# A gated attention and feed-forward block on one core: context loaded in tiles, Wq and Wk handled one by one, new queue orders

## The chip, the cores and the metric

The kernel runs on one core of a Trainium2 chip. The core has five engines that run side by side: TensorE (PE in the profile) multiplies, VectorE (DVE) and ScalarE (ACT) work on tiles, GpSimd (POOL) does small and elementwise work, SyncE (SP) here only issues transfers. The metric is the device time of one execution in microseconds (us).

## The reference

Four batches of 512 rows. Per batch, with `x` (512 x 512) and a context `ctx` (512 x 256):

```python
query, key = ctx @ Wq.T + bq, ctx @ Wk.T + bk             # 512 x 128 each
attention  = softmax(query @ key.T)                        # 512 x 512, rows
x = x + tanh(g_xattn) * (layernorm(x) @ attention.T)
o = (layernorm(x) @ weight) * scale                        # weight is 512 x 512
o = o * tanh(|o|) / |o|, then its row norm clipped to 0.99 # |o| is the row norm
x = x + tanh(g_ffn) * o
```

All in float32, with the output compared in that precision.

## The kernel before

A batch is worked on in row tiles of 128, so there are 4 x 4 = 16 row tiles (b, l). Nothing loops at run time: each engine has its own list of steps, written out by hand (L198-L284 for SP's queue, L350-L445 for POOL, L557-L712 for ACT, L861-L1060 for DVE, L1176-L1246 for PE), and an engine does its list strictly in order. A step waits on semaphores for what it needs; a step that waits holds all that stands behind it on the same engine.

Front of the program. SP issues the loads of the context of batch 0 as one transfer (`load_ctx`, L160), of four tiles of x, of two more contexts and of the weight. ACT's queue issues Wq, Wk, the biases and the gates (L557-L562). PE runs ten products of a zeroed tile (`keep_busy`, L1069), then turns the context of batch 0 (`turn_ctx`, L1073, eight 128 x 128 transpositions in two groups j = 0, 1), and Wq and Wk together (`turn_weights_qk`, L1165), runs two more zero products, and starts the projections (`project`, L1084). ACT copies group 0 of the turned context (`copy_ct`, L462) and the turned weights in one piece (`copy_wqk`, L543); DVE copies group 1 (`copy_ct2`, L726) after the statistics of the first x tile (`stats_x`, `moments_x`, L749-L755). For batches 0 and 1 query, key and energy are plain float32 products; for batches 2 and 3 every operand is split into a high and a low part and each product is three matmuls (`split_product`, L1064).

Then, for every batch: `energy` (L1103), the row maximum on DVE (`row_max`), `exp` on ACT, the reciprocal (`row_inv`), and the attention in two float16 parts, `p_hi` on ACT and `p_lo` on DVE. The normalised x is made on POOL (`norm_x`) and split in two parts by `x_hi` (ACT) and `x_lo` (DVE). Both pairs are turned by transfers that SP issues (`turn_p`, `turn_x`) into `pt` and `xt`. `attend` (L1123) multiplies them, 12 matmuls per row tile; `add_attention` (DVE, L761) reads its bank and frees it for the attend after the next. The second layernorm goes through `stats_y`, `rstd_y`, `norm_z`, `z_hi`, `z_lo` and `turn_z` into `ffn` (L1146), again 12 matmuls; only the last row tile is turned on PE (`turn_z(3, 3)`, L1139). Behind an ffn come `square` (ACT, row norms), `norm_o` (POOL, for two row tiles together, except the last two), `clamp_v`, `invert_v`, `tanh_o`, `factor_o` and `final` (DVE, L815), and the store. ffn number n reuses the bank of number n - 3 and so waits for `final` of it (L1159):

```python
elif n > 2:
    pe.wait_ge(final_done, n - 2)
```

`weights_max` (DVE, L828, 2,048 columns) needs all four `scale_weights` (POOL, L321), and `weights_hi` and `weights_lo` make the two parts of the weight that the first ffn needs.

Of the kernel before, what the change touches and what calls it, by code (L numbers as in the profile page):

```python
# [11 lines left out]
ACT = mybir.ActivationFunctionType  # L12
# [14 lines left out]
def gated_block(nc, x, ctx, g_xattn, g_ffn, wq, bq, wk, bk, w, scale, out):  # L27
    P = 128
# [9 lines left out]
    with ExitStack() as stack:  # L38
# [89 lines left out]
        w_turn_bank = ffn_ps[0]  # L128
        w_max_bank = ffn_ps[2]

        wqk_in, bias_in, gates_in, w_in, scale_in = sems("wqk_in bias_in gates_in w_in scale_in")
        ctx_in = [sem(f"ctx_in{b}") for b in range(B)]
        x_in = [[sem(f"x_in{b}{l}") for l in range(T)] for b in range(B)]
# [25 lines left out]
        def _(sp):  # L159
            def load_ctx(b):  # L160
                sp.dma_start(ctx_rows[:, b, :, :], ctx[b].rearrange("(t p) c -> p t c", p=P)).then_inc(ctx_in[b], 16)

# [35 lines left out]
            load_ctx(0)  # L198
            load_x(0, 0)
            load_x(0, 1)  # L200
            load_x(0, 2)
            load_x(0, 3)
            load_ctx(1)
            load_ctx(2)
            load_weights()
# [5 lines left out]
            load_x(1, 2)  # L211
            turn_p(0, 1)
            turn_p(0, 2)
            turn_p(0, 3)
            load_x(1, 3)
# [3 lines left out]
            load_x(2, 2)  # L219
            turn_x(0, 3)  # L220
            load_x(2, 3)
            turn_p(1, 0)
            turn_x(1, 0)
            turn_p(1, 1)
            turn_p(1, 2)
            turn_p(1, 3)
            load_ctx(3)
            turn_x(1, 1)
            load_x(3, 0)
            load_x(3, 1)  # L230
            turn_z(0, 0)
            turn_z(0, 1)
            load_x(3, 2)
            turn_x(1, 2)
            turn_p(2, 0)
            turn_x(1, 3)
            turn_p(2, 1)
            turn_z(0, 2)
# [4 lines left out]
            store(0, 0)  # L243
            turn_x(2, 1)
            load_x(3, 3)
            turn_z(1, 0)
            store(0, 1)
            turn_z(1, 1)
            turn_x(2, 2)
            store(0, 2)  # L250
            turn_x(2, 3)
            turn_z(1, 2)
            turn_p(3, 0)
            turn_z(1, 3)
            turn_x(3, 0)
            turn_p(3, 1)
            turn_p(3, 2)
            turn_p(3, 3)
            store(0, 3)
            turn_z(2, 0)  # L260
            store(1, 0)
            store(1, 1)
            turn_x(3, 1)
            turn_x(3, 2)
            turn_z(2, 1)
            store(1, 2)
            store(1, 3)
            turn_z(2, 2)
            turn_z(2, 3)
            turn_x(3, 3)  # L270
            store(2, 0)
            turn_z(3, 0)
            turn_z(3, 1)
            turn_z(3, 2)
# [12 lines left out]
        def _(pool):  # L287
# [73 lines left out]
            rstd_x(0, 2)  # L361
            norm_x(0, 2)
            rstd_x(0, 3)
            scale_weights(0)
            scale_weights(1)
            scale_weights(2)
            scale_weights(3)
            mean_x(1, 0)
            mean_x(1, 1)
            norm_x(0, 3)  # L370
            rstd_x(1, 0)
# [899 lines left out]
```

## Time and profile before

| what | us |
|---|---|
| median of 3 runs | 130.82 (130.06 to 131.76) |
| the profiled execution | 130.24 |
| its span, first to last instruction | 128.2 |
| PE, DVE, ACT, POOL busy in the span | 118.5, 103.3, 82.5, 79.4 |

The rest of the profiled execution's time, 130.24 - 128.2 = 2.04 us, lies around the span. A group of rows names line, engine, operation, the tile that is written and read, the shape and the count; "idle before" is what the engine stood still before the instruction, with what released it. PE's records overlap: a matmul of 512 columns is shown with 379 ns, but the next one starts some 0.22 us after it, so on PE starts are to be compared.

### The profile page before, as it was taken

To read this page: it belongs to the slowest core of one execution; us is meant where nothing else is said; L and a number is where in the kernel's file an instruction comes from. 1 tells how busy PE (TensorE), PEld (TensorE's weight loads), DVE (VectorE), ACT (ScalarE), POOL (GpSimd) and SP (SyncE) were. 2 spreads that over 40 slices of the span, in tenths; PEclk is the share of its full clock that TensorE was granted. 3 is DMA by queue.
4 is the path that set the end of the run, shared out by engine and by line. 5 is a ranking of instruction groups with operands and counts; after the bars stand their busy time and mean duration, and the time that the engine had idled before them with its cause. 6 is when DMAs were issued, how large, how long until landed. Compare 5 with 4: busy or idle time off the path is not lost.

```text
span 128.2 us, 1986 instructions
## 1 busy us (share of the span) xinstructions
PE 118.5 (92%) x517; PEld 57.9 (45%) x517; DVE 103.3 (81%) x241; ACT 82.5 (64%) x206; POOL 79.4 (62%) x149
## 2 busy tenths in 40 slices
PE   6989998999999889999999999999999999999920
PEld 2444453564644445745544444444444444445400
DVE  0069889999999967997999799779999487491962
ACT  0453799899999958969968959917444323423330
POOL 2056879562059762689899789988876566215110
PEclk9999999999999999999999999999999999999995
DMA  2989999799999985898898969998996845772062
GB/s 55 337 235 376 337 229 228 155 211 167 278 229 208 242 245 88 124 199 167 152 212 213 236 151 196 130 240 203 278 175 202 154 92 128 151 215 84 16 229 82
DMA packets 58042, 24.51 MB, mean 191 GB/s; under 512 B 50864, under 2 KB 53424, under 8 KB 58032
## 3 DMA queue, kind: packets, MB, share of 16 engines
q1 hardware_dynamic: 57024, 23.99, 83.8%
q10 hardware_dynamic: 1008, 0.40, 1.4%
q8 instruction: 4, 0.07, 0.2%
q14 instruction: 6, 0.05, 0.1%
HBM read 7.87 MB, written 4.19 MB: 94 GB/s over the span
## 4 chain that ended last, share of the span: by engine, by line
PE 58%; DVE 14%; DMA 4%; ACT 4%; SPq 3%; issue 2%; POOL 1%; POOLq 0%; DVEq 0%
PE ffn_ps L1065 10%; PE ffn_ps L1067 10%; PE ffn_ps L1066 10%; PE pv_ps L1065 8%; PE pv_ps L1066 7%; PE pv_ps L1067 7%; DVE p_parts L746 5%; DMA xt<-x_parts 4%; SPq L181 3%; DVE neg_max L738 2%; DVE w_max L830 2%; ACT probs L475 2%; PE front_ps L1067 1%; PE front_ps L1065 1%; PE front_ps L1066 1%
## 5 line engine op out<-in xcount | busy, mean ns | idle before, releaser
L1065 PE MATMUL pv_ps<-pt,xt 128*128 128x512 f16 x64 | 24.3, 379 | 1.3 <-DMA pt<-p_parts 0.7
L1066 PE MATMUL pv_ps<-pt,xt 128*128 128x512 f16 x64 | 24.3, 379 | 0.0
L1067 PE MATMUL pv_ps<-pt,xt 128*128 128x512 f16 x64 | 24.3, 379 | 0.0
L1065 PE MATMUL ffn_ps<-w_hi,zt 128*128 128x512 f16 x60 | 22.8, 379 | 0.0
L1066 PE MATMUL ffn_ps<-w_hi,zt 128*128 128x512 f16 x60 | 22.7, 379 | 0.0
L1067 PE MATMUL ffn_ps<-w_lo,zt 128*128 128x512 f16 x60 | 22.7, 379 | 0.0
L527 ACT ACTIVATE wqk_full<-ffn_ps,f_unit 128x512 bf16<-128x512 f32 x15 | 10.2, 681 | 11.8 <-PE ffn_ps L1067 11.8
L520 ACT ACTIVATE z_parts<-zn 128x512 f16<-128x512 f32 x15 | 9.4, 626 | 12.9 <-POOL zn L342 12.9
L318 POOL TENSOR_SCALAR xn<-x_rows,x_nm,x_rstd 128x512 f32<-128x512 f32 x16 | 13.8, 861 | 4.6 <-DVE x_parts L759 3.9
L342 POOL TENSOR_SCALAR zn<-y_rows,y_nm,y_rstd 128x512 f32<-128x512 f32 x16 | 15.3, 954 | 1.7 <-issue 1.5
L785 DVE TENSOR_TENSOR z_parts<-zn,z_parts 128x512 f16<-128x512 f32 x15 | 11.1, 748 | 3.5 <-ACT z_parts L520 3.3
L746 DVE SCALAR_TENSOR_TENSOR p_parts<-probs,p_factor,p_parts 128x512 f16<-128x512 f32 x16 | 13.2, 822 | 0.5 <-ACT p_parts L486 0.5
L509 ACT ACTIVATE x_parts<-xn 128x512 f16<-128x512 f32 x16 | 9.8, 619 | 3.9 <-POOL xn L318 3.9
L348 POOL TENSOR_TENSOR norm<-sq_sum,half 128x2 f32<-128x2 f32 (+1 forms) x9 | 6.4, 713 | 9.2 <-ACT wqk_full L527 9.2
L759 DVE TENSOR_TENSOR x_parts<-xn,x_parts 128x512 f16<-128x512 f32 x16 | 11.5, 716 | 0.5 <-ACT x_parts L509 0.5
L768 DVE SCALAR_TENSOR_TENSOR y_rows<-pv_ps,y_gate,x_rows 128x512 f32<-128x512 f32 x16 | 11.7, 738 | 0.0
L486 ACT ACTIVATE p_parts<-probs,p_factor 128x512 f16<-128x512 f32 x16 | 11.4, 716 | 0.1
L818 DVE SCALAR_TENSOR_TENSOR y_rows<-ffn_ps,f_all,y_rows 128x512 f32<-128x512 f32 x15 | 10.9, 741 | 0.0
L773 DVE BATCH_NORM_STATS2 y_bn<-y_rows 128x6 f32<-128x512 f32 x16 | 10.9, 681 | 0.0
L1065 PEld LDWEIGHTS pv_ps<-pt,xt 128*128 128x128 f16 x64 | 6.2, 98 | 10.1 <-issue 2.3
L307 POOL TENSOR_TENSOR x_rstd<-x_ve,minus_half 128x1 f32<-128x1 f32 x16 | 10.1, 634 | 1.0
L475 ACT ACTIVATE probs<-front_ps,neg_max 128x512 f32<-128x512 f32 x14 | 9.5, 678 | 1.6 <-DVE neg_max L738 1.4
(130 smaller groups left out, 233.6 us busy)
## 6 DMA issues: line engine op xcount, KB each, us to landing
x_rows<-in_x SPq DMA_DIRECT2D x16, 256.0 KB, 4.8
out<-y_rows SPq DMA_DIRECT2D x15, 256.0 KB, 2.3
ctx_rows<-in_ctx SPq DMA_DIRECT2D x4, 512.0 KB, 6.7
ws_rows<-in_L_ffn_weight SPq DMA_DIRECT2D x1, 1024.0 KB, 11.5
scale_all<-in_L_ffn_scale SPq DMA_DIRECT2D x1, 256.0 KB, 11.6
xt<-x_parts SPq DMA_TRANSPOSE x16, 3.7
pt<-p_parts SPq DMA_TRANSPOSE x16, 3.2
zt<-z_parts SPq DMA_TRANSPOSE x15, 3.2
```

Source lines behind the costliest of these rows:

```text
L318: pool.tensor_scalar(xn[:, l % 2, :], x_rows[:, b, l, :], x_nm[:, b, l:l + 1], x_rstd[:, b, l:l + 1], ALU.add, ALU.mult).then_inc(xn_done, 1)
L342: pool.tensor_scalar(zn[:, l % 2, :], y_rows[b % 2][:, l, :], y_nm[:, b, l:l + 1], y_rstd[:, b, l:l + 1], ALU.add, ALU.mult).then_inc(zn_d ...
L475: act.activation(probs[:, m, :], energy_bank(b, m)[:, :], ACT.Exp, bias=neg_max[:, b, m:m + 1], accum_out=exp_sum[:, b, m:m + 1]).then_inc ...
L486: act.activation(p_parts[:, m, 0, :], probs[:, m, :], ACT.Copy, scale=p_factor[:, b, m:m + 1]).then_inc(p_hi_done, 1)
L746: dve.scalar_tensor_tensor(out=p_parts[:, m, 1, :], in0=probs[:, m, :], scalar=p_factor[:, b, m:m + 1], in1=p_parts[:, m, 0, :], op0=ALU.m ...
L759: dve.tensor_tensor(x_parts[:, l, 1, :], xn[:, l % 2, :], x_parts[:, l, 0, :], ALU.subtract).then_inc(x_lo_done, 1)
L768: dve.scalar_tensor_tensor(out=y_rows[b % 2][:, l, :], in0=pv_ps[n % 2][:, :], scalar=y_gate[:, 0:1], in1=x_rows[:, b, l, :], op0=ALU.mult ...
L773: dve.bn_stats(y_bn[:, b, l, :], y_rows[b % 2][:, l, :]).then_inc(y_bn_done, 1)
L785: dve.tensor_tensor(z_parts[:, l, 1, :], zn[:, l % 2, :], z_parts[:, l, 0, :], ALU.subtract).then_inc(z_lo_done, 1)
L1065: pe.matmul(dst, lhs_hi, rhs_hi, start=start, stop=False)
L1066: pe.matmul(dst, lhs_lo, rhs_hi, start=False, stop=False)
L1067: return pe.matmul(dst, lhs_hi, rhs_lo, start=False, stop=stop)
```

## The change

Five edits of the code, and new orders of all five lists. The steps themselves and their shapes stay the same, except that the turned weights are copied in two halves.

```diff
-        w_turn_bank = ffn_ps[0]
+        w_turn_bank = ffn_ps[0], ffn_ps[2]
...
+            def load_ctx0(t):
+                sp.dma_start(ctx_rows[:, 0, t, :], ctx[0, t * P:(t + 1) * P, :]).then_inc(ctx0_in[t], 16)
...
-            def copy_wqk():
-                act.wait_ge(w_turned, 1)
-                act.activation(wqk_full[:, :], w_turn_bank[:, :], ACT.Copy).then_inc(wqk_full_done, 1)
+            def copy_wqk(i):
+                c = slice(i * C, (i + 1) * C)
+                act.wait_ge(w_turned, i + 1)
+                act.activation(wqk_full[:, c], w_turn_bank[i][:, c], ACT.Copy).then_inc(wqk_full_done, 1)
...
             def turn_ctx(b, j):
-                if j == 0:
+                if j == 0 and b > 0:
                     pe.wait_ge(ctx_in[b], 16)
...
                 for t in range(T):
+                    if j == 0 and b == 0:
+                        pe.wait_ge(ctx0_in[t], 16)
...
# project
-                    pe.wait_ge(wqk_full_done, 1)
+                if b == 0:
+                    pe.wait_ge(wqk_full_done, i + 1)
...
-            def turn_weights_qk():
-                pe.wait_ge(wqk_in, 32)
-                for i in range(T):
-                    last = pe.transpose(w_turn_bank[:, i * P:(i + 1) * P], wqk_rows[:, i * P:(i + 1) * P], ident[:, :])
+            def turn_weights_qk(i):
+                pe.wait_ge((wq_in, wk_in)[i], 16)
+                for j in range(i * CT, (i + 1) * CT):
+                    last = pe.transpose(w_turn_bank[i][:, j * P:(j + 1) * P], wqk_rows[:, j * P:(j + 1) * P], ident[:, :])
                 last.then_inc(w_turned, 1)
...
-            keep_busy(10, pv_ps[0])
+            keep_busy(9, pv_ps[0])
...
-            turn_weights_qk()
-            keep_busy(2, pv_ps[0])
+            turn_weights_qk(0)
+            turn_weights_qk(1)
```

The semaphore of the loads of Wq and Wk becomes two, one for each. The new orders, as far as the prediction speaks of them (step names with batch and tile; "|" parts stretches):

```
SP    load_ctx0(0..3)  load_x(0,0..2)  load_ctx(1)  weight, scale  load_x(0,3)  load_ctx(2) | turn_x(0,0) turn_x(0,1)
      load_x(1,0..1) turn_p(0,0..3) load_x(1,2) load_x(1,3) load_x(2,0) turn_x(0,2) load_x(2,1) turn_p(1,0) turn_x(0,3)
      turn_p(1,1) turn_x(1,0) turn_p(1,2) turn_p(1,3) turn_x(1,1) ...
ACT   copy_ct(0,0) copy_wqk(0) copy_wqk(1) weights_qk_hi copy_q(0,0) gate_tanh x_hi(0,0) copy_ct(1,0) x_hi(0,1) exp(0,0) ...
DVE   copy_ct2(0,1) stats_x(0,0) moments_x(0,0) weights_qk_lo stats_x(0,1) moments_x(0,1) stats_x(0,2) copy_k(0,1) x_lo(0,0)
      copy_ct2(1,1) row_max(0,0) ... p_lo(0,2) turn_lo(2,0) p_lo(0,3) row_max(1,0) turn_lo(2,1) row_max(1,1) row_inv(1,0)
      row_max(1,2) row_max(1,3) x_lo(0,2) weights_max row_inv(1,1) p_lo(1,0) project_lo(2,0) x_lo(0,3) project_lo(2,1) ...
      ... z_lo(3,2) clamp_v(2,1) invert_v(2,1) factor_o(2,1) final(2,2) final(2,3) z_lo(3,3) clamp_v(3,0) ...
POOL  ... rstd_x(0,2) scale_weights(0..1) norm_x(0,2) rstd_x(0,3) scale_weights(2) norm_x(0,3) mean_x(1,0) scale_weights(3) ...
      ... rstd_y(3,3) norm_o(2,1) norm_z(3,3) norm_o(3,0) ...
PE    9 zero products, turn_ctx(0,0..1), turn_weights_qk(0..1), project(0,0..1), turn_ctx(1,0..1), energy(0,0..3),
      project(1,0..1), turn_ctx(2,0..1), energy(1,0..3), project(2,0..1), attend(0,0..1), energy(2,0..2), attend(0,2),
      turn_weights_max, attend(0,3), energy(2,3), attend(1,0..2), turn_ctx(3,0..1), ffn(0,0), attend(1,3), ffn(0,1),
      ffn(0,2), project(3,0..1), ffn(0,3), attend(2,0), energy(3,0..1), ffn(1,0), attend(2,1), ffn(1,1), energy(3,2..3),
      attend(2,2), ffn(1,2), ffn(1,3), ffn(2,0), attend(2,3), ffn(2,1), attend(3,0..3), ffn(2,2), ffn(2,3), ffn(3,0),
      turn_z(3,3), ffn(3,1), ffn(3,2), ffn(3,3)
```

The order before has `attend(3, 3)` between ffn(2, 3) and ffn(3, 0), `turn_z(3, 3)` behind ffn(3, 1), attend(1, 1) to attend(1, 3) spread among turn_ctx(3), ffn and project(3), and turn_ctx(2, 0) ahead of project(1); `add_attention(3, 3)` stands between `factor_o(2, 1)` and `final(2, 2)` there.

## Rows read from the trace of the kernel before

**Rows 1.** Stretches: us; busy PE, PEld, DVE, ACT, POOL; clock, DMA, GB/s.

```profile
0.00:5.60 5.60, 4.43 (x10) 1.34 (x10) 0.27 (x1) 1.28 (x1) 0.76 (x8) 1.00 0.57 183
5.60:8.10 2.50, 1.95 (x15) 1.46 (x15) 1.52 (x4) 1.46 (x3) 0.39 (x3) 1.00 0.90 233
8.10:46.00 37.90, 35.61 (x137) 18.34 (x137) 35.66 (x70) 33.02 (x84) 24.59 (x44) 1.00 1.06 242
46.00:122.40 76.40, 76.39 (x356) 36.76 (x356) 63.22 (x160) 45.71 (x117) 53.14 (x95) 1.00 0.81 170
122.40:128.20 5.80, 0.14 (x1) 0.00 (x0) 2.60 (x10) 0.98 (x3) 0.55 (x1) 0.73 0.37 133
```

**Rows 2.** Waits of PE: line, releaser, us, times, longest.

```profile
PE pv_ps L1065 <- DMA xt<-x_parts: 0.6, 1, 0.6
...
PE front_ps L1117 <- issue: 0.6, 1, 0.6
...
PE pv_ps L1081 <- DMA ctx_rows<-in_ctx: 0.3, 1, 0.3
```

**Rows 3.** PE in the front: start, us, line, operation, count.

```profile
1.17 4.45 PE L1071 MATMUL pv_ps<-warm 128*128 128x512 bf16 x10 [1.17 <-DVE warm L861]
...
5.66 1.07 PE L1081 MATMUL front_ps<-ident,ctx_rows 128*128 128x128 f32 x8
...
6.57 0.60 PE L1168 MATMUL ffn_ps<-ident,wqk_rows 128*128 128x128 f32 x4
...
7.00 0.59 PE L1071 MATMUL pv_ps<-warm 128*128 128x512 bf16 x2
...
8.13 3.67 PE L1097 MATMUL front_ps<-ct_full,wqk_full 128*128 128x512 f32 x8 [0.53 <-DVE ct_full L728]
...
12.06 1.09 PE L1081 MATMUL pv_ps<-ident,ctx_rows 128*128 128x128 f32 x8 [0.25 <-DMA ctx_rows<-in_ctx]
...
13.26 2.81 PE L1117 MATMUL front_ps<-qk_full 128*128 128x512 f32 x6
```

**Rows 4.** Front transfers: count, KB, us from issue to landing.

```profile
ctx_rows<-in_ctx SPq DMA_DIRECT2D x1, 512.0 KB, 4.8
...
wqk_rows<-in_L_xattn_Wq ACTq DMA_DIRECT2D x1, 128.0 KB, 3.4
...
wqk_rows<-in_L_xattn_Wk ACTq DMA_DIRECT2D x1, 128.0 KB, 4.7
...
x_rows<-in_x SPq DMA_DIRECT2D x1, 256.0 KB, 7.3
...
ctx_rows<-in_ctx SPq DMA_DIRECT2D x1, 512.0 KB, 8.5
...
gates<-in_g_ffn ACTq DMA_DIRECT2D x1, 0.5 KB, 7.2
```

**Rows 5.** DVE in the front: start, us, line, operation.

```profile
6.54 0.70 DVE L751 BATCH_NORM_STATS2 x_bn<-x_rows 128x6 f32<-128x512 f32 x1 [5.43 <-DMA x_rows<-in_x]
...
7.37 0.66 DVE L728 COPY ct_full<-front_ps 128x512 f32<-128x512 f32 x1
```

**Rows 6.** DVE, SP's queue and PE up to attend(1,0).

```profile
31.42 0.75 DVE L746 SCALAR_TENSOR_TENSOR p_parts<-probs,p_factor,p_parts 128x512 f16<-128x512 f32 x1
...
32.48 1.90 SPq L181 DMA_TRANSPOSE pt<-p_parts  x1
...
35.87 4.12 SPq L181 DMA_TRANSPOSE pt<-p_parts  x3
...
42.22 0.38 PE L1065 MATMUL pv_ps<-pt,xt 128*128 128x512 f16 x1 [0.70 <-DMA pt<-p_parts]
```

**Rows 7.** PE, ACT and DVE from ffn(2,3) to final(2,2).

```profile
108.78 0.38 PE L1067 MATMUL ffn_ps<-w_lo,zt 128*128 128x512 f16 x1
...
109.67 0.67 ACT L527 ACTIVATE wqk_full<-ffn_ps,f_unit 128x512 bf16<-128x512 f32 x1
...
113.10 0.74 DVE L818 SCALAR_TENSOR_TENSOR y_rows<-ffn_ps,f_all,y_rows 128x512 f32<-128x512 f32 x1
```

More of the change, by code:

```diff
@@ L249, in _ @@
             turn_x(2, 2)
+            turn_z(1, 2)
+            turn_x(2, 3)
+            turn_p(3, 0)
             store(0, 2)
-            turn_x(2, 3)
-            turn_z(1, 2)
-            turn_p(3, 0)
             turn_z(1, 3)
+            store(0, 3)
+            turn_z(2, 0)
             turn_x(3, 0)
+            turn_z(2, 1)
             turn_p(3, 1)
@@ L927, in _ @@
             weights_lo(3)
-            row_inv(2, 0)
             row_inv(2, 1)
             z_lo(0, 1)
+            stats_y(0, 3)
+            add_attention(1, 1)
+            moments_y(0, 3)
+            z_lo(0, 2)
+            row_inv(2, 2)
+            row_inv(2, 3)
+            p_lo(2, 0)
+            p_lo(2, 1)
+            stats_y(1, 0)
+            moments_y(1, 0)
             turn_lo(3, 0)
+            z_lo(0, 3)
+            stats_y(1, 1)
+            x_lo(2, 0)
+            add_attention(1, 2)
@@ L932, in _ @@
             turn_lo(3, 1)
-            stats_y(0, 2)
-            x_lo(1, 2)
-            row_inv(2, 2)
-            moments_y(0, 2)
-            add_attention(1, 0)
-            row_inv(2, 3)
-            stats_y(0, 3)
-            p_lo(2, 0)
-            moments_y(0, 3)
-            x_lo(1, 3)
-            p_lo(2, 1)
+            p_lo(2, 2)
+            clamp_v(0, 0)
+            moments_y(1, 1)
+            invert_v(0, 0)
+            p_lo(2, 3)
+            factor_o(0, 0)
+            final(0, 0)
@@ L959, in _ @@
-            p_lo(2, 3)
-            final(0, 0)
+            stats_y(1, 3)
+            final(0, 1)
+            moments_y(1, 2)
+            x_lo(2, 2)
+            moments_y(1, 3)
+            clamp_v(0, 1)
+            invert_v(0, 1)
+            z_lo(1, 1)
+            row_max(3, 0)
             row_max(3, 1)
-            x_lo(2, 1)
-            add_attention(1, 2)
+            add_attention(2, 0)
+            factor_o(0, 1)
+            final(0, 2)
+            stats_y(2, 0)
             row_inv(3, 0)
-            stats_y(1, 2)
@@ L1034, in _ @@
             z_lo(3, 0)
+            final(2, 0)
+            add_attention(3, 3)
+            stats_y(3, 3)
+            final(2, 1)
+            moments_y(3, 3)
             z_lo(3, 1)
-            final(2, 1)
             z_lo(3, 2)
```

466 lines of the change are left out of this document (224 added, 242 removed).

## The prediction

> **What bounds the kernel now.** I read the stretches first. From 46.0 to 122.4 us PE is busy 76.39 of 76.40 us [rows 1]: nothing there can be had without taking matmuls away, and the change takes none of those away. The 5.8 us behind it are the tail of the last row tile. So the time is the point at which PE starts its real work, plus its work, plus its waits, plus the tail. The waits lie in the stretch 8.1 to 46.0: 35.61 of 37.90 us are busy, 2.29 us are idle [rows 1], and the view of PE's waits names them: 0.3 us for the context of batch 1, 0.6 us ahead of the energies of batch 1 ("issue": its query and key copies) and 0.6 us for `xt` [rows 2]; a fourth, 0.7 us for `pt`, stands at attend(1, 0) [rows 6]. DVE is the engine nearest to full there, 35.66 of 37.90 us [rows 1]. Next I read the timeline of PE up to that first projection at 8.13 us: ten zero products from 1.17 us, the context turned from 5.66, the weights from 6.57, two zero products at 7.00, and 0.53 us of idling [rows 3]. The landings say why 5.66: the context was issued at 0.72 and took 4.8 us, so it landed at 5.5 [rows 4]. DVE says why 8.13: its half of the turned context was copied from 7.37 to 8.03, behind the statistics of x that ran from 6.54 [rows 5], though both halves had been turned by about 6.75 (the next group starts at 6.57 [rows 3], and I allow 0.2 us until another engine sees such an end).
>
> **The front, part by part.** Four tile loads: SP issues one per half microsecond, so the last goes out near 2.3 us. Wq, a transfer of a tile's size issued at 0.73, took 3.4 us and Wk, issued at 1.18 behind it, 4.7 us; the whole context was down at 5.5 [rows 4]. The last tile cannot be down before Wq was, at 4.1, and hardly later than the whole was; I take 5.2, nearest to the upper end, since the same bytes run through the same engines and only the x rows no longer run beside them. The ten zero products take 4.45 us, the last one shown with some 0.6 us, so they are (4.45 - 0.6) / 9 = 0.43 us apart [rows 3]; the ninth makes room at 1.17 + 9 x 0.43 = 5.0 and doesn't stand in the way. The first seven transpositions need not wait for the last tile: the group j = 0 waits for it in its fourth, then come four more at 0.11 us [rows 3], and both halves are turned at about 5.95. DVE copies at once, as the copy now heads its list: 0.66 us [rows 5], to 6.65. Wq alone is turned by 6.0 and copied by ACT behind the first half of the context, near 6.7. The two zero products (0.43 us of PE) are gone. The first projection can start at 6.85, with the last tile at 5.53 at 7.15, with it at 4.1 not before 6.7, since the ninth zero product ends at 5.0. I take 7.0, 1.1 us earlier than now. Heading DVE's list costs nothing: DVE was idle until 6.54 anyway, and the statistics that now follow at 6.65 come 0.1 us later, or as late as x lands.
>
> Splitting Wq and Wk adds one wait on PE, for Wk, landed at 5.9, ahead of its transposition at 6.0; behind it stands the first projection, and if Wk were late by 0.5 us that would be late by as much. The copies in two halves are one instruction more on ACT, between 0 and a full copy (0.66 us on DVE [rows 5]), on an engine that then waits for the projection; I take 0.
>
> Clock: the zero products are 0.43 us apart, twice the 0.215 us per matmul of the stretch 46.0 to 122.4 (76.4 / 356), so they ran at the 1.2 GHz level; the transpositions from 5.66 on are 0.11 us apart, as they are at 12.06 [rows 1, 3], so at 2.4 GHz. The profile's clock column shows 1.00 throughout [rows 1], so the spacing is what tells. Transpositions that start at 5.0 may still meet the lower level. The Trainium skill (TensorE: Matmul & The Clock Gate, "What's actually happening") says that the rise comes with time of sustained activity, not with a number of matmuls, and at a moment that varies from run to run. By it the first three transpositions would take twice 0.11 us and the first projection would start at 7.3; by the rows alone it is the 7.0 above. The trace has a single rise, between 5.0 and 5.66, and cannot tell the two apart.
>
> What is late next is the context of batch 1. The projection takes 3.51 us (8.13 to 11.64: eight records at 0.43 and a first one 0.08 longer), so PE would turn that context at 10.5. Now it landed at 3.48 + 8.5 = 12.0 [rows 4], behind x(0, 3). In the new order it stands right behind x(0, 2), which landed at 2.3 + 7.3 = 9.6. Its 512 KB took some 1.4 us behind x(0, 3) (10.6 to 12.0), so 11.0; bounds are 10.5 (no wait) and 12.0 (no gain). The start of that group moves from 12.06 [rows 3] to 11.0: **1.05 us** earlier, and by this the 7.0 or 7.3 of the projection doesn't matter. The loads put back, x(0, 3) and `load_ctx(2)`, now come behind the weight and the scale: 2,048 KB after ctx(1) at 512 KB in 1.4 us are 5.6 us, so the third context is down at 16.6, while PE turns it at 19; they cost nothing. `gate_tanh` now stands ahead of `x_hi(0, 0)` on ACT and waits for the gates, issued at 3.4 and landed 7.2 us later, at 10.6 [rows 4]; `x_hi(0, 0)` comes some 1.5 us later for it, and behind it stand `copy_ct(1, 0)` (needed at 15.5, done by 12.3) and `turn_x(0, 0)` on SP's queue (issued near 12.5, wanted by the attend at 26).
>
> **The waits up to 46 us.** I walked the new lists with 0.6 to 0.75 us for each step of 512 columns on DVE and ACT [rows 5, 6], 0.43 us for a record of a plain float32 product [rows 3] and 1.4 us for an issue of SP's transposing transfers [rows 6]. Energies of batch 0 run from 12.0 to 15.5, the second projection, no longer behind a `turn_ctx`, to 19.0, turn_ctx(2) to 19.9. The copies of query and key end near 19.9, as the two other tiles of the softmax are ahead of them by then: the 0.6 us go. All four energies of batch 1 end at 23.5, the split projection starts when `turn_lo(2, 1)` is done at 23.1 to 23.9; no wait or 0.4 us. attend(0, 0) starts near 26.4 to 27. For attend(1, 0) `p_lo(1, 0)` counts: now it starts at 31.42, its `turn_p` is through SP at 34.4 and the three others from 35.87 to 40.0, one every 1.4 us [rows 6], and PE had its last at 42.2, having waited 0.7 us [rows 6]. In the new list `p_lo(1, 0)` stands ahead of both `project_lo` and `x_lo(0, 3)`, 1.9 us on DVE, and DVE is 1 us ahead: 28.5. The last `turn_p` is then issued when `p_lo(1, 3)` is done, at 35, and landed by 38.7; PE comes at 39.9. The 0.7 us go, and the 0.6 us for `xt` of attend(1, 1) go too (`x_lo(1, 1)` near 36.7, landed near 41, PE at 42.5). Each of the three can also stay: bounds 0 and 1.9 us. I take all three, **1.9 us**, and put against them **0.4 us** of waits that the walk doesn't see (between the sizes in rows 2; the bounds are 0 and the 2.29 us of the present order).
>
> **The end.** Here the new order makes a wait. ffn(3, 1) needs the bank that `final(2, 2)` frees. Now ffn(2, 3) ends at 109.0, `square` starts at 109.67 behind a `z_hi`, and `final(2, 2)` ends at 113.84, behind `add_attention(3, 3)` [rows 7]: 4.84 us. attend(3, 3) and ffn(3, 0), 2 x 2.58 us at 12 x 0.215, cover it. In the new order only ffn(3, 0) and `turn_z(3, 3)` (four transpositions, 0.43) stand between: 3.0 us. The chain without `add_attention` (0.74 us, of the same form as `final`) and without the 0.5 us that `square` stood behind `z_hi` is 3.6 us, with the latter 4.1. PE waits 0.6 to 1.1 us; I take **0.7 us**. That `turn_z(3, 3)` also waits for `norm_z` behind `norm_o(2, 1)` lies within it. Elsewhere from 46 to 104 us, attends come up to 11 us earlier and the energies of batch 3 up to 13 us later; in the same walk each `final`, `zt` and `pt` is ready 0.5 to 5 us ahead. The nearest is `final(0, 0)` ahead of ffn(0, 3), at about 60.5 to 61.5 against 61.7. The tail stays 5.8 us.
>
> Sum: -1.05 - 1.9 + 0.4 + 0.7 = **-1.85 us**. On the profiled execution's 130.24 us (span 128.2 and 2.04 around it) that is 128.4; the median of the runs is 0.58 above that execution, so on it 129.0 us, 1.4% less.
>
> **Rivals.**
> 1. All of it comes: no unseen waits, ctx(1) at 10.5, `final` as quick as the stall's lower bound or hidden. Then -1.55 - 1.9 - 0.2 (the first energies' wait behind the turned context, 12.06 + 0.9 to 13.26 [rows 3]) + 0.6 = -3.05: 127.8 us. For it: the walk has room of 0.7 to 1.5 us at the waits that go. Against: the four waits that the present order has in the same stretch.
> 2. The start is earlier but DVE, 94% busy from 8.1 to 46, decides what follows: the waits for `pt` and `xt` stay, and new ones eat the rest. -1.05 + 0.4 + 0.7 = 0.05: 130.9 us. For it: DVE's share [rows 1]. Against: reordering is what moves `p_lo` ahead.
> 3. Slower: the clock. Nine zero products, then transpositions with gaps, and no zero products before the projection leave PE at 1.2 GHz. If the first projection runs at that level, its eight records cost 0.43 us more each, 3.4 us, less 0.5 that waits for ctx(1) anyway: PE is 1.9 us later than now after it; if the energies of batch 0 do so too, 3.4 us more. With the later terms (-1.9 + 0.4 + 0.7 = -0.8) that is 131.9 or 135.3. It decides by whether the first projection's records are 0.43 or 0.86 us apart. For it: the transpositions come right where the level changes. Against: the level was up at 5.66, right behind the zero products, and 0.5 us without work before 8.13 didn't lower it [rows 3].
> 4. The tile loads bring nothing (last tile at 5.53 or later): the projection starts at 7.15 to 7.5, and ctx(1) still decides; within the forecast.
>
> **Chances.** Forecast 0.5, rival 1 0.2, rival 2 0.23, rival 3 0.07. Predicted 129.0 us; the range for 8 in 10 goes from 127.3 (rival 1, and half a microsecond for the unknown bounds) to 131.0 (rival 2). 2% is 2.6 us, about what a measurement of this kernel tells from no change: under 128.2 lies rival 1 and the edge of the forecast, 0.25; over 133.4 only the second half of rival 3, 0.05; the rest, 0.7, lies between.
>
> **What would show it.** The first projection at 7.0 to 7.3, the turned context of batch 1 at 11.0, energies of batch 1 at 20, attend(1, 0) at 40; a PE wait of 0.7 us for `final` at ffn(3, 1), a new row in the view of waits; PE's last matmul about 1.9 us earlier than 122.2. It is wrong if waits for `pt` or `xt` are still there, if PE waits between 46 and 104 us, or if records of the front are 0.86 us apart.

## The result, and the profile after

The changed kernel took 132.50 us (median of 20 runs, 131.62 to 134.47), the kernel before 131.61 us beside it (20 runs, 129.73 to 134.30): a ratio of 1.0108, 95% interval 1.0074 to 1.0142. So it is 1.1% slower, inside the 2% called no change, and outside the predicted range. The profiled execution after is one of the longer ones, 134.24 us with a span of 132.2, and PE's clock stood at its lower level for some 3.4 us of it ahead of the tail; the one before (130.24 us) lay 1.4 us under the median that 20 runs gave. The ratios leave out every run that is over 1.5% above the fastest of its kernel, the medians don't, so that the two can differ by some tenths of a per cent, and by 1.2% for one kernel below, 7 of whose 12 runs are left out.

PE's front in the changed kernel (start, us, line, operation, tiles, count, idle before):

```profile
1.17 3.87 PE L1080 MATMUL pv_ps<-warm 128*128 128x512 bf16 x9 [1.17 <-DVE warm L870]
4.88 0.38 PE L1092 MATMUL front_ps<-ident,ctx_rows 128*128 128x128 f32 x2
5.59 0.33 PE L1092 MATMUL front_ps<-ident,ctx_rows 128*128 128x128 f32 x1 [0.33 <-DMA ctx_rows<-in_ctx]
8.00 1.20 PE L1092 MATMUL front_ps<-ident,ctx_rows 128*128 128x128 f32 x5 [2.08 <-DMA ctx_rows<-in_ctx]
9.00 1.06 PE L1180 MATMUL ffn_ps<-ident,wqk_rows 128*128 128x128 f32 x4
10.19 4.36 PE L1109 MATMUL front_ps<-ct_full,wqk_full 128*128 128x512 f32 x8
14.39 1.04 PE L1092 MATMUL pv_ps<-ident,ctx_rows 128*128 128x128 f32 x8
15.49 2.81 PE L1129 MATMUL front_ps<-qk_full 128*128 128x512 f32 x6
...
24.05 2.38 PE L1129 MATMUL front_ps<-qk_full 128*128 128x512 f32 x5 [0.58 <-ACT qk_full L476]
```

Read against [rows 3]: the transpositions do start earlier, at 4.88 instead of 5.66, but the fourth tile landed at 7.95 in this execution, so the first projection is at 10.19 where it was at 8.13, and the turned context of batch 1 at 14.39 where it was at 12.06. The transfers issued in the same first microseconds (x count, KB, us to landing; the first row is the third and the fourth tile, whose median of 4.9 is that of 3.9 and 5.8):

```profile
ctx_rows<-in_ctx SPq DMA_DIRECT2D x2, 128.0 KB, 4.9
b_q<-in_L_xattn_bq ACTq DMA_DIRECT2D x1, 0.5 KB, 3.5
b_k<-in_L_xattn_bk ACTq DMA_DIRECT2D x1, 0.5 KB, 6.0
```

The fourth tile and `b_k`, issued together at 2.1 us, both landed near 8.0. The stretches show PE's clock behind its 2 us of idling (busy columns as in [rows 1], then the clock):

```profile
4.80:8.10 3.30, 0.89 (x5) 0.38 (x4) 0.00 (x0) 0.06 (x1) 0.00 (x0) 1.00 0.51 123
8.20:11.50 3.30, 3.16 (x11) 2.27 (x10) 1.81 (x4) 1.99 (x4) 0.49 (x2) 0.50 0.73 257
11.70:46.00 34.30, 32.75 (x126) 16.96 (x125) 32.51 (x65) 29.15 (x75) 23.13 (x40) 1.00 1.02 220
```

PE is busy 0.89 of 3.30 us, and for the next 3.3 us the granted clock is 0.50, the 1.2 GHz level: the transpositions are 0.21 us apart and the first record of the projection 0.985. The waits of PE after, to be held against [rows 2] (line, releaser, us, times, longest):

```profile
PE front_ps L1092 <- DMA ctx_rows<-in_ctx: 2.4, 2, 2.1
PE pv_ps L1080 <- DVE warm L870: 1.2, 1, 1.2
PE ffn_ps L1074 <- DVE y_rows L827: 1.1, 2, 0.7
PE pv_ps L1074 <- DMA pt<-p_parts: 0.9, 1, 0.9
PE front_ps L1129 <- ACT qk_full L476: 0.6, 1, 0.6
PE pv_ps L1074 <- DVE y_rows L777: 0.3, 1, 0.3
```

Of the three waits that were to go, only `xt` is gone; the query copy (0.6) and `pt` (0.9) are still there, and `y_rows` (the `final` that frees an ffn bank) is new, 1.1 us in two places. attend(1, 0) starts at 44.74 (before: 42.22 [rows 6]); from there to the end of the span it is 132.2 - 44.74 = 87.5 us, before 128.2 - 42.22 = 86.0.

### The profile page after: what moved, and what is told of

Read it like the earlier page. It is cut to its first block and busy times, and to the rows that moved or that the text cites. A ratio compares the mean times of both kernels' runs of the same rounds, so it can differ in the third digit from the quotient of the medians.

```text
span 132.2 us, 1984 instructions
## 1 busy us (share of the span) xinstructions
PE 119.8 (91%) x514; PEld 58.6 (44%) x514; DVE 104.3 (79%) x241; ACT 82.6 (62%) x207; POOL 78.8 (60%) x149
## 5 line engine op out<-in xcount | busy, mean ns | idle before, releaser
L325 POOL TENSOR_SCALAR xn<-x_rows,x_nm,x_rstd 128x512 f32<-128x512 f32 x16 | 14.8, 922 | 4.9 <-DVE x_parts L768 3.7
L349 POOL TENSOR_SCALAR zn<-y_rows,y_nm,y_rstd 128x512 f32<-128x512 f32 x16 | 14.2, 885 | 1.6 <-issue 1.4
L794 DVE TENSOR_TENSOR z_parts<-zn,z_parts 128x512 f16<-128x512 f32 x15 | 10.6, 708 | 3.3 <-ACT z_parts L527 3.3
L755 DVE SCALAR_TENSOR_TENSOR p_parts<-probs,p_factor,p_parts 128x512 f16<-128x512 f32 x16 | 12.7, 802 | 0.0
L768 DVE TENSOR_TENSOR x_parts<-xn,x_parts 128x512 f16<-128x512 f32 x16 | 12.1, 757 | 0.1
```

The costliest lines, as they stand in the source:

```text
L325: pool.tensor_scalar(xn[:, l % 2, :], x_rows[:, b, l, :], x_nm[:, b, l:l + 1], x_rstd[:, b, l:l + 1], ALU.add, ALU.mult).then_inc(xn_done, 1)
L349: pool.tensor_scalar(zn[:, l % 2, :], y_rows[b % 2][:, l, :], y_nm[:, b, l:l + 1], y_rstd[:, b, l:l + 1], ALU.add, ALU.mult).then_inc(zn_d ...
L755: dve.scalar_tensor_tensor(out=p_parts[:, m, 1, :], in0=probs[:, m, :], scalar=p_factor[:, b, m:m + 1], in1=p_parts[:, m, 0, :], op0=ALU.m ...
L768: dve.tensor_tensor(x_parts[:, l, 1, :], xn[:, l % 2, :], x_parts[:, l, 0, :], ALU.subtract).then_inc(x_lo_done, 1)
```

## The experiments

All ratios are to the kernel before, run beside each kernel on the same chip (23 to 29 runs of it per batch, medians 131.06 to 131.46). Single profiles differ by microseconds in the front, so a verdict rests on the ratio, and a profile only says where. Where the ratio is within 0.5% of 1, the medians of all runs are given beside it, as the two don't always agree.

**The kernel before once more,** unchanged, one execution.

> The kernel before, unchanged, for a second profile, since its first profiled execution (130.24 us) was 1.3 us under the median of its later runs. If single executions differ by the landings of the front loads and by when the clock rises, this one shows a first projection or a context of batch 1 that is later than 8.1 and 12.0 us and the same distances behind attend(1, 0).

134.08 us. ctx of batch 1 landed at 13.51 (12.01 before), PE waited 2.0 us for it, and the energies behind ran at the lower clock:

```profile
13.56 1.14 PE L1081 MATMUL pv_ps<-ident,ctx_rows 128*128 128x128 f32 x8 [1.95 <-DMA ctx_rows<-in_ctx]
14.49 4.43 PE L1117 MATMUL front_ps<-qk_full 128*128 128x512 f32 x6
```

Six energies took 4.43 us here and 2.81 in [rows 3]. The same code thus spreads over 4 us, and it does so ahead of attend(1, 0): that starts at 46.73 here and at 42.22 in [rows 6], and from there to the end of the span it is 85.4 and 86.0 us.

**The tile loads, both ways.** Whole load put back into the changed kernel (`load_ctx(0)` for the four `load_ctx0`), and the four tile loads alone put into the kernel before:

```diff
-            load_ctx(0)
+            load_ctx0(0)
+            load_ctx0(1)
+            load_ctx0(2)
+            load_ctx0(3)
```

> The changed kernel with the context of batch 0 in one load again, all new orders kept. Theory S (the split: the fourth tile goes out at 2.1 us, behind the loads of the biases, whose packets of 4 bytes hold it up until 8.0 us): the context is down at 5.5, the first projection starts at 7.0 to 7.5 us instead of 10.2, its records are 0.43 us apart, and the time falls to 129.0 to 130.5 us. Theory C (the clock: nine zero products and none before the projection leave PE slow): the projection starts early but its records are 0.86 us apart, 131.5 us or more. Theory O (the new orders themselves are slower): front as under S, but the time stays at 131.5 us or above because waits of PE behind 20 us eat the gain.

> The kernel before with only the context of batch 0 in four tile loads and PE waiting for each. Theory S: the fourth tile lands at 7.5 to 8 us instead of 5.5, PE idles over 1.5 us and may fall to the lower clock, 132.5 to 134 us. Theories C and O: no change from before, 131.6 us.

Whole load: 131.47 us, 1.0031 (0.9995 to 1.0066). Tile loads alone: 132.83 us, 1.0132 (1.0081 to 1.0184). In the latter the tiles landed at 3.85, 4.50, 6.15 and 7.47, PE waited for two of them, and the clock fell as in the changed kernel (the last row is a stretch, as above, at 0.50):

```profile
6.20 0.33 PE L1090 MATMUL front_ps<-ident,ctx_rows 128*128 128x128 f32 x1 [1.10 <-DMA ctx_rows<-in_ctx]
7.51 1.33 PE L1090 MATMUL front_ps<-ident,ctx_rows 128*128 128x128 f32 x5 [0.98 <-DMA ctx_rows<-in_ctx]
...
10.64 3.75 PE L1106 MATMUL front_ps<-ct_full,wqk_full 128*128 128x512 f32 x8
...
7.40:10.80 3.40, 3.19 (x12) 2.26 (x13) 1.49 (x4) 1.63 (x3) 0.58 (x3) 0.50 0.78 251
```

So the tile loads cost 1.3% alone, and without them the changed kernel can't be told from the one before (medians 131.47 and 131.45). They carry the loss as far as it stands clear of noise. But the whole load didn't bring the gain of theory S either: its projection starts at 8.76, not at 7.0 to 7.5.

**Why the last tile is late.** Three kernels. (a) The biases' and gates' loads moved from ACT's queue to SP's behind x(0, 0). (b) The same loads kept on ACT, but issued behind the copies that ACT makes in the front, SP's queue untouched. (c) Tiles 2 and 3 issued by ACT ahead of Wq and Wk:

```diff
+            for t in (2, 3):
+                act.dma_start(ctx_rows[:, 0, t, :], ctx[0, t * P:(t + 1) * P, :]).then_inc(ctx0_in[t], 16)
             act.dma_start(wqk_rows[:, 0:C], wq).then_inc(wq_in, 16)
```

> The changed kernel with its four tile loads, but the loads of the biases and the gates issued by SP behind x(0, 0). Theory S, in the form that the 4-byte packets are what holds the fourth tile up: the fourth tile is down by 5.3 us, the first projection starts at 6.9 to 7.4 us, 129.0 to 130.5 us. If instead it is the split as such (four issues, four completions, whatever runs beside): the fourth tile still lands at 7.5 to 8 us and the time stays at 132 us. The biases land later, at 9 to 11 us, so the copy of the query may wait up to 1 us.

> The changed kernel, all four tile loads kept, with the four small loads issued by ScalarE later: the biases behind its copies of Wq and Wk, the gates behind copy_q(0,0), gate_tanh behind p_hi(0,3). SyncE's queue is as in the changed kernel. Theory A (the last tile is late by the 4-byte packets beside it, and ctx of batch 1 by those of the gates): the last tile lands by 5.9 instead of 7.95, the first projection begins by 7.5 at 0.43 us a record, ctx of batch 1 lands by 11.2, and the time falls by about 1.3 us against the changed kernel, ratio to before 1.000 to 1.004. Theory B (the last tile is late by its place in SyncE's queue and the x rows behind it): it still lands past 7, ratio 1.008 or more. The biases may come late for copy_q (it needs them near 11); then a wait of 0.5 us or so stands ahead of the energies of batch 0.

> The changed kernel with tiles 2 and 3 of ctx of batch 0 issued by ScalarE ahead of Wq and Wk, tiles 0 and 1 by SyncE as before. Theory A (the split costs by its late last tile: SP issues it 2.1 us into the span, behind three others of 0.46 each): all four are issued by about 1.2 us, the last lands by 5.0 to 5.3, PE's wait for it is under 0.5 us, the first projection begins by 7.0 to 7.5, and the time is that of the changed kernel with one whole load: ratio to before 1.003 to 1.005, 131.3 to 131.7 us. Theory B (four tile loads are late as such, whoever issues them): the last still lands past 6.5, ratio 1.010 or more. Wq and Wk come about 0.9 us later; if they end the wait in the place of the tile, the first projection stays past 8.

(a) 132.53 us, 1.0119 (1.0072 to 1.0165); (b) 135.26, 1.0273 (1.0231 to 1.0315); (c) 132.96, 1.0117 (1.0074 to 1.0160). The last tile landed at 5.80, 5.68 and 4.18 and the projection's records were 0.43 us apart from near the start: in (a) and (b) it began at 7.44 and 7.43. The lateness was gone, and nothing was won, since each kernel made something else late. In (a) x and ctx of batch 1 stood behind the small loads on SP's queue: ctx at 12.75, a wait of 1.7 us (first row). In (c) it was Wq and Wk, and then ctx:

```profile
12.79 1.09 PE L1092 MATMUL pv_ps<-ident,ctx_rows 128*128 128x128 f32 x8 [1.68 <-DMA ctx_rows<-in_ctx]
...
PE pv_ps L1092 <- DMA ctx_rows<-in_ctx: 1.3, 1, 1.3
...
PE ffn_ps L1180 <- DMA wqk_rows<-in_L_xattn_Wq: 1.0, 1, 1.0
...
PE ffn_ps L1180 <- DMA wqk_rows<-in_L_xattn_Wk: 0.6, 1, 0.6
```

In (b) it was the biases themselves, 512 bytes each, issued at 7.1 and 7.5 us beside the x rows, ctx and the weight:

```profile
b_q<-in_L_xattn_bq ACTq DMA_DIRECT2D x1, 0.5 KB, 6.3
b_k<-in_L_xattn_bk ACTq DMA_DIRECT2D x1, 0.5 KB, 6.9
```

They landed at 13.4 and 14.4, the bias additions waited, and so did PE, 3.2 us; its clock then fell:

```profile
11.13 1.09 PE L1092 MATMUL pv_ps<-ident,ctx_rows 128*128 128x128 f32 x8
15.42 4.51 PE L1129 MATMUL front_ps<-qk_full 128*128 128x512 f32 x6 [3.19 <-DVE qk_full L743]
```

Theory A of (b) was right on the tile and wrong on the time. The last tile's landing in executions with the small loads beside it was 7.95, 7.47 and 5.99 (next run), without them 5.80 and 5.68: so they may be a part of the lateness in some executions. Three executions against two don't show it, as the same loads in the same order landed 2 us apart (7.95 in the changed kernel, 5.99 in the next).

**Lateness or clock.** Zero products ahead of the waits for tiles 2 and 3:

```diff
+                        keep_busy((0, 0, 2, 5)[t], pv_ps[0])
                         pe.wait_ge(ctx0_in[t], 16)
```

> The changed kernel with two more zero products before PE's wait for tile 2 and five more before its wait for tile 3, so that PE isn't idle there. Theory A (of the split's cost about 0.8 to 1.2 us is the lower clock that follows PE's idle 2 us): the first projection's records are 0.43 apart from the first or second, the projection begins at 10.0 or so as before but ends 0.8 earlier, and the ratio to before is 1.003 to 1.005. Theory B (it is the late tile alone): the ratio stays at 1.009 to 1.012.

132.11 us, 1.0072 (1.0044 to 1.0101), full clock in the profile, runs close together (131.91 to 133.07). Against the changed kernel's 1.0108 that is 0.4% less, between the two theories, with intervals that overlap. The run doesn't price the lateness alone: the last tile landed at 5.99, and then the zero products themselves held its transpositions up to 7.18:

```profile
5.99 0.27 PE L1093 MATMUL front_ps<-ident,ctx_rows 128*128 128x128 f32 x1
6.10 1.24 PE L1080 MATMUL pv_ps<-warm 128*128 128x512 bf16 x5
7.18 0.71 PE L1093 MATMUL front_ps<-ident,ctx_rows 128*128 128x128 f32 x5
```

The mean granted clock of every run says more. The profiles whose clock fell ahead of the tail have a mean of 0.974 to 0.983, all others one of 0.987 to 0.999, so a run at 0.985 or less is counted here as one with a fall:

| kernel | runs with a fall | their median us | median of the others |
|---|---|---|---|
| changed | 7 of 20 | 133.45 | 131.93 |
| changed, with these zero products | 0 of 12 | | 132.11 |
| changed, whole load | 0 of 12 | | 131.47 |
| before, with tile loads | 3 of 6 | 132.88 | 132.78 |

Of the kernel before it is 3 of 121. In the changed kernel the runs with a fall take 1.5 us more, and without them its mean is 132.23 instead of 132.69 us, where the kernel before has 131.54: some 0.5 of 1.15 us is the clock, about what the zero products gave back. The rest isn't the clock, and in the old order with tile loads, by three runs each, nearly all of the loss is not.

**What is left without the tile loads.** The kernel with the whole load, and with 10 and 2 zero products as before (new orders and halved weight copy left); nine zero products and no two in the kernel before; the halved copy alone in the kernel before; the orders alone:

```diff
-            keep_busy(9, pv_ps[0])
+            keep_busy(10, pv_ps[0])
...
             turn_weights_qk(1)
+            keep_busy(2, pv_ps[0])
```

> The changed kernel with the context in one load and the zero products of the kernel before (ten, and two ahead of the projection); only the orders and the halved copy are left of the change. Theory C (with nine and none PE drops to the lower clock in part of the runs, as in the profile of the run with the context whole, where the transpositions were 0.21 us apart): transpositions 0.11 us apart, the first projection at 7.4 to 8.0 us instead of 8.8, and 0.5 to 1.0 us less than that run: 130.5 to 131.0. Theory O (the orders make waits of their own behind 20 us, 0.8 us for pt, 0.9 for the query copy, 1.0 for final): the earlier start is given back, 131.3 us or more.

> The kernel before with nine zero products and none ahead of the projection. Theory C: the transpositions or the first records run at the lower clock in the profile, and the time rises by 0.5 to 1.5 us, to 132.0 to 133.0. If the zero products are not needed: the same 131.5 us, or up to 0.4 us less.

> The kernel before with one edit of the change alone: Wq and Wk waited for, turned and copied one by one, the whole ctx load, all orders and the 10 and 2 zero products as before. Theory A (the halved copies count nothing, as the prediction had it): the first projection begins within 0.3 us of 8.1 and the ratio to before is 0.997 to 1.003. Theory B (part of the 0.5% that is left in the run with the new orders alone is this edit): a wait of PE for Wk or for the copy ahead of the key half, ratio 1.003 or more.

> The new orders alone: the changed kernel with ctx of batch 0 whole, 10 and 2 zero products, and Wq and Wk waited for, turned and copied at once as before. Theory A (the 0.5% of the run with orders and halved copy is the halved copy, which cost 0.5% alone): the ratio to before is 0.998 to 1.002. Theory B (the halved copy's 0.5% is part of what differs from run to run in the front, and the orders cost 0.5% by their waits for final and zt): the ratio stays at 1.003 to 1.006. In both, the waits ahead of ffn(0,2), ffn(0,3) and ffn(3,1) are there, 1.5 us together.

Orders and halved copy 131.28 us, 1.0049 (1.0013 to 1.0084); zero products alone 131.24, 1.0000 (0.9970 to 1.0029); halved copy alone 131.84, 1.0046 (1.0021 to 1.0072); orders alone 131.46, 1.0028 (0.9995 to 1.0060). The kernel before has medians of 131.06, 131.06, 131.43 and 131.46 beside them, so by the medians of all runs the four cost 0.2, 0.2, 0.4 and 0.0 us. The zero products cost nothing that shows. Of the two others, alone and together, 0.3 to 0.5% by the ratios is 0.0 to 0.3% by the medians, and the parts don't add: a cost under 0.5% isn't settled here, nor the share of either. The halved copy's profile shows no wait that could be its own (its first projection is at 8.27, as before). Where the orders give and take shows in two distances, in us:

| kernel | first projection to attend(1,0) | attend(1,0) to the end of the span |
|---|---|---|
| before; with 9 and 0 zero products; with halved copy | 34.1; 35.9; 36.7 | 86.0; 85.9; 85.6 |
| changed; whole load; orders and halved copy | 34.6; 34.4; 33.9 | 87.5; 87.2; 87.2 |

With the new orders the first distance is at most 2.8 us shorter and at most 0.5 longer, and the second is 1.2 to 1.9 us longer. The second is the one that repeats. The same steps of PE stand ahead of attend(1, 0) in both orders, and in all ten profiles that keep the new orders of the steps it is 86.9 to 87.6 us (median 87.14), in all eight with the old ones 85.4 to 86.2 (median 85.87): the new orders lose some 1.3 us there, 1 us of it in waits of at most 0.8 us each. Ahead of attend(1, 0) the profiles show them winning some of it back: with the whole load and the gates' loads where they were, it starts at 42.2, 44.0, 45.0 and 46.7 in the four profiles of the old orders, and at 42.05 to 43.1 in five of the new. The runs lie closer together too, 130.84 to 131.82 us for the orders alone and 129.66 to 132.47 for the kernel before beside them. In the run with orders and halved copy, attend(1, 0) waits and then three ffn steps, ffn(0, 2), ffn(0, 3) and ffn(3, 1):

```profile
42.05 0.38 PE L1067 MATMUL pv_ps<-pt,xt 128*128 128x512 f16 x1 [0.75 <-DMA pt<-p_parts]
59.10 0.39 PE L1067 MATMUL ffn_ps<-w_hi,zt 128*128 128x512 f16 x1 [0.29 <-DMA zt<-z_parts]
64.83 0.38 PE L1067 MATMUL ffn_ps<-w_hi,zt 128*128 128x512 f16 x1 [0.22 <-DVE y_rows L820]
...
115.61 0.38 PE L1067 MATMUL ffn_ps<-w_hi,zt 128*128 128x512 f16 x1 [0.72 <-DVE y_rows L820]
```

**Can the new waits be moved?** The whole-load kernel with the last steps ordered as before; and the kernel of orders and halved copy with ffn(0, 3) and attend(2, 0) in each other's place on PE:

```diff
-            ffn(0, 3)
             attend(2, 0)
+            ffn(0, 3)
```

> The changed kernel with the context in one load, and the end in the order of the kernel before (attend(3, 3) between ffn(2, 3) and ffn(3, 0), turn_z(3, 3) behind ffn(3, 1), add_attention(3, 3) behind factor_o(2, 1)). If the wait of ffn(3, 1) for final(2, 2) is worth what its row shows, 0.7 to 0.8 us less than the run with the context whole alone. If the tail only moves the wait (to turn_z(3, 3) or to ffn(3, 3)), the same time within 0.3 us.

> The changed kernel with ctx whole and 10 and 2 zero products, and with ffn(0,3) and attend(2,0) in each other's place on PE, so that ffn(0,3) doesn't come just behind the add of its block. Theory A (the new order's waits behind attend(1,0) are paid one by one): PE's wait of 0.4 us ahead of ffn(0,3) goes, and the time falls by 0.4 to 0.5 us, to a ratio of about 1.001. Theory B (the vector engine is what is late, and the wait goes to the next consumer): the ratio stays at 1.005 and the 0.4 us shows ahead of attend(2,0) or ffn(3,1).

The old tail: 131.81 us, 1.0077 (1.0040 to 1.0113), no better; the 0.7 us at ffn(3, 1) went, the `zt` of ffn(2, 2) became late by 0.7, and the distance behind attend(1, 0) is 87.4 as with the new tail. The swap: 136.77 us, 1.0367 (1.0314 to 1.0421). Both theories fell; what was late is attend(2, 0):

```profile
67.70 0.38 PE L1067 MATMUL pv_ps<-pt,xt 128*128 128x512 f16 x1 [3.08 <-DMA pt<-p_parts]
```

Its probabilities aren't there 2.6 us earlier, and behind this wait the clock fell for 3.4 us. PE's order is in step with the other lists, and one swap on one engine only shows who is next.

**An earlier front.** The gates' two loads, which nothing needs in the front, issued by SP behind the weight instead of by ACT ahead of everything: in the kernel before (with `copy_ct2` first on DVE and `gate_tanh` later), the same with zero products ahead of the two waits for energies (the second group also waits for the first `exp`), the same with the biases late as well; in the kernel of orders and halved copy, and in that of the orders alone.

```diff
-            act.dma_start(gates[:, 0:1], g_xattn.rearrange("(a n) -> a n", a=1).to_broadcast([P, 1])).then_inc(gates_in, 16)
...
             load_weights()
+            sp.dma_start(gates[:, 0:1], g_xattn.rearrange("(a n) -> a n", a=1).to_broadcast([P, 1])).then_inc(gates_in, 16)
...
```

> The kernel before with three small edits: the loads of the gates issued by SP behind the weight, their tanh on ACT later (behind the last p_hi of batch 0), and DVE's copy of the turned context ahead of the statistics of x. If the 4-byte packets hold the front loads up: x(0, 1), x(0, 2) and the context of batch 1 land 0.5 to 1 us earlier (11.0 to 11.5), the first projection starts at 7.5 instead of 8.1, and the time falls by 0.5 to 1.0 us, to 130.5 to 131.0. If DVE's stretch from 20 to 36 us decides whatever the front does: the same within 0.3 us.

> The kernel before with the gates' loads behind the weights (as in the run with that edit alone), and with two zero products ahead of the first energies and five ahead of the second, so that PE isn't idle while it waits for ctx of batch 1 and for the query copy. Theory A (the runs at 132 us of that kernel are those in which the clock falls after one of these waits): fewer such runs, median 130.0 to 130.6, ratio to before 0.99 to 0.995. Theory B (the clock falls elsewhere): the times stay at two levels, 130 and 132 us, ratio 0.998 to 1.002.

> The kernel before with the gates' loads behind the weight, gate_tanh behind p_hi(0,3), copy_ct2 first on VectorE, and the biases' loads issued by ScalarE behind its copy of Wq and Wk. Theory A (small loads in the first 3 us hold up the large ones): ctx of batch 0 lands by 5.2, Wk by 5.4, the first projection begins by 7.3, ctx of batch 1 lands by 10.7; as the copies of the query and key of batch 1 end the wait ahead of its energies, the ratio is 0.990 to 0.998. Theory B: biases late for copy_q or the middle decides all the same, ratio 0.998 to 1.005.

> The changed kernel with ctx of batch 0 whole and 10 and 2 zero products, and the two gates' loads issued by SyncE behind the weight, gate_tanh behind p_hi(0,3). Theory A (the 4-byte packets of the gates hold up ctx of batch 1): it lands by 11.0 instead of 11.8 us, the energies of batch 0 begin by 12.2 and attend(1,0) by 41.4; if the waits behind it stay, the ratio to before is 0.998 to 1.001, 0.6 us less than the same kernel without this edit. Theory B (what decides the middle is the vector and scalar engines, rival 2 of the prediction): attend(1,0) stays at 42 although ctx comes earlier, and the ratio stays at 1.004 to 1.006.

> The new orders and the gates' loads behind the weight, with Wq and Wk copied at once: the candidate to beat both kernels. Theory A (halved copy costs 0.5%, gates early cost 0.8%, orders nothing): ratio to before 0.990 to 0.995, 130.2 to 130.7 us. Theory B: as with the halved copy, 0.995 to 0.999.

| kernel | median us (before, beside it) | ratio | ctx of batch 1 landed | runs with a fall |
|---|---|---|---|---|
| before, gates late | 132.30 (131.06) | 0.9978 (0.9931 to 1.0025) | 10.72 | 8 of 12 |
| the same, PE kept busy | 131.53 (131.35) | 1.0008 (0.9976 to 1.0040) | 10.66 | 0 of 12 |
| before, gates and biases late | 133.42 (131.43) | 1.0159 (1.0126 to 1.0192) | 10.36 | 5 of 6 |
| orders and halved copy, gates late | 130.85 (131.43) | 0.9967 (0.9938 to 0.9997) | 10.01 | 0 of 12 |
| orders alone, gates late | 131.27 (131.46) | 1.0020 (0.9982 to 1.0057) | 10.03 | 0 of 12 |

With the gates away, ctx of batch 1 lands 1.3 to 1.8 us earlier each time than in the first profile of the same kernel with them. Of that, at best 0.8% comes through (0.9967 against 1.0049 in another batch), at worst nothing. In the kernel before, the wait only went to the next place; its energies of batch 1 waited 0.6 us and now 1.5:

```profile
12.99 2.81 PE L1117 MATMUL front_ps<-qk_full 128*128 128x512 f32 x6 [0.73 <-DVE qk_full L734]
...
22.46 2.81 PE L1117 MATMUL front_ps<-qk_full 128*128 128x512 f32 x6 [1.49 <-issue]
...
23.48 2.81 PE L1117 MATMUL front_ps<-qk_full 128*128 128x512 f32 x6 [1.48 <-issue]
```

That profile is one of four runs of 12 without a fall, 129.97 to 131.27 us; the eight with one took 131.88 to 132.90. The ratio says no change, the median of all 1.2 us slower. Keeping PE busy there ended the falls and took the median back to that of the kernel before, as its theory A had it of the falls; but it also moved the energies of batch 1 to 23.48 (the last row), and the 130 us that A expected of runs at full clock weren't reached. With the biases late too, PE waited 2.5 us for the key's bias addition, as in (b) above. The fourth kernel is the only one whose interval lies under 1, by 0.03%; it is the best of the study, by the medians 0.6 us under the kernel before. The fifth, which lacks only the halved copy, didn't repeat it: no gain by the ratio, 0.2 us by the medians.

## Why the prediction was wrong

The time came out 3.5 us over the forecast, by these steps:

1. **"I take 5.2", with bounds 4.1 and 5.53 for the last tile: failed, and with it the sign.** It landed at 7.95, 7.47 with the tile loads alone, and 5.99 at best where the loads go out in this order. The lower bound was taken from Wq, issued at 0.73, and the upper one from the whole load, issued at 0.72; but the fourth tile goes out at 2.1 us and lands in company of what is issued then. `b_k`, issued at 2.1 us in both kernels, landed 5.8 us later in the kernel before, at 7.9, and would have been the nearer neighbour. Rival 4, "the tile loads bring nothing", had the mechanism without its size: they cost 1.3% [the run with them alone]. Without the small loads beside it the tile still landed at 5.7 to 5.8, past the upper bound. In the changed kernel a part of the loss came by PE's idling ahead of the tile, after which the clock fell (step 6).
2. **"The start of that group moves from 12.06 to 11.0": failed.** ctx of batch 1 landed at 13.52 (12.59 in the run with zero products between the tiles), and at 11.6 to 12.1 in the five profiles of the new orders with the whole load and the gates' loads ahead. Against the 12.0 of [rows 4] that is next to nothing. But in the other three profiles of the old orders with the whole load and the gates' loads ahead it landed at 12.9 to 13.5, so 12.0 was an early one, and against the mean of the four (12.9) the new orders win 1.1 us. The forecast 1.05 may be right as a difference; the 11.0 taken from one execution was not. Moving the gates' 1 KB too bought 1.5 to 1.8 more. The step "512 KB took 1.4 us behind x(0, 3)" counted bytes, and the small loads have hardly any.
3. **"-1.9" for three waits: 0.6 of it right.** `xt` went in the changed kernel (it is there with 0.3 in (b) and 0.8 in the last kernel); the query copy stayed at 0.5 to 0.9 and `pt` at 0.3 to 1.1 in the ten profiles with the new orders. This is rival 2 (the waits stay), and an earlier front bears it out: attend(1, 0) came earlier there (41.36), and `pt` was still late by 0.74. `p_lo(1, 0)` was predicted at 28.5 and started at 30.9 with the whole load, 31.42 before. That it is DVE's share which holds them, as rival 2 has it, was not tested; the swap shows only that one step on PE doesn't move them.
4. **"+0.7" at ffn(3, 1): right, 0.72 in all ten profiles. "+0.4" unseen: right in size by luck.** It was put ahead of 46 us; what came was 0.35 of `y_rows` at ffn(0, 3), which the prediction had down as just ready, and 0.3 for an attend, both between 46 and 104 us, one of its own signs of being wrong. Behind attend(1, 0) the new orders lose 1.3 us, not 0.7.
5. **The zero products at nothing: right** (1.0000). **The halved copy at nothing:** not borne out alone (1.0046); in the two pairs with and without it under the new orders it was once the slower (1.0049 against 1.0028) and once the faster (0.9967 against 1.0020).
6. **The clock, rival 3: its path is half right.** In the profile of the changed kernel the level was up in time behind the nine zero products: the first two transpositions, at 4.88, are 0.11 us apart. In the two profiles with nine zero products, the new orders and the whole load it wasn't: the transpositions are 0.21 us apart and the projection's first record takes 0.90 and 0.92. What cost more was a fall later, behind 2 us of idling, which the rival didn't have, in 7 of 20 runs and some 0.5 us on the mean. It isn't all: (c) has the full clock in its profile and in four of six runs, and the run with zero products between the tiles in all runs, and they are still 1.2 and 0.7% slower. That the moment of the rise varies from run to run (the Trainium skill, TensorE: Matmul & The Clock Gate, "What's actually happening") agrees with the traces: the eight transpositions that start at 5.7 to 5.85 us took 1.06 us with orders, halved copy and late gates, 1.72 with the halved copy alone and 1.94 in the whole-load kernel.
7. **The base.** The sum was made against an execution at 130.24 us. Its front was a good one: attend(1, 0) at 34.1 us behind the first projection, against 38.8 in the second profile of the same code and 35.9 and 36.7 in two of nearly the same. Waits taken from a good execution were small, and the median to be beaten was 131.6.

Put together with measured terms, for the whole-load kernel against the first profile: nothing at ctx of batch 1, -0.6 for `xt`, and 1.2 to 1.3 us of new waits behind attend(1, 0), so some 0.6 to 0.7 us slower; the ratios 1.0031 and 1.0049 are 0.4 and 0.6 us. That they agree so well is in part luck, as the front of one execution differs from the next by more. With the tile loads another 1.0 to 1.7 us, some 0.5 of it by the clock in the changed kernel; how the rest divides between the late tile and the late ctx of batch 1 stays open, as no run changes one without the other.

## What to carry to other kernels

A transfer that is split lands with its last piece, and the last piece's neighbours are those issued when it is issued: price it by the row of what goes out at that moment, not by the whole transfer's, and count small loads as well as bytes. The reordering of all engines' lists moved waits here rather than removing them, with DVE 94% busy, so the sum of the waits named in one profile is not what can be had. Profile the kernel before more than once, for the waits of one execution can be a third of those of the next. Look at the granted clock of every run too: a kernel whose clock falls in some of its runs has two levels of time, and one profile shows one of them.

## What was not expected of the hardware

- Small loads take as long as the large ones beside them, 6.3 and 6.9 us for 512 bytes issued beside the x rows, ctx and the weight, and those of the gates hold large ones up: ctx of batch 1 landed at 10.0 to 10.7 us in the kernels with the gates' two loads behind the weight, and at 11.6 to 13.6 in the 13 with them on ACT's queue in the front (11.1 in (b), where ACT issues them later). That it is the number of their pieces was argued, not shown; no run changes that alone.
- In four profiles PE's granted clock fell to the 1.2 GHz level for 3.4 us of the front: behind a wait of 2.1 us (changed kernel), two of 1.1 and 1.0 close together (tile loads alone), one of 1.95 (kernel before again) and one of 3.2 (b); in a fifth, the swap, it fell at 68 us behind one of 3.1. Behind others, of 2.5 us (gates and biases late) and 2.1 (the second wait of the kernel before again), it stayed at 2.4 GHz. The same kernel does both: of the six runs with gates and biases late the profiled one alone has no fall. By these rows the length of one wait doesn't decide it.
